# New static orders of stages for the five engines of a fused attention, delta-rule and feed-forward kernel

**Profiler page.** How to read it: one execution, slowest core, us unless ns; L and a number is a source line. 1 busy time by engine, 2 the same in 40 slices (tenths; PEclk the granted TensorE clock), 3 DMA queues, 4 the chain that set the end, 5 groups by cost and what they waited for, 6 DMA issues and landing times.

```text
span 354.5 us, 6495 instructions; the slowest of 8 cores (346.1 to 354.5 us)
## 1 busy us (share of the span) xinstructions
PE 299.4 (84%) x2414; PEld 240.5 (68%) x2414; DVE 240.3 (68%) x650; ACT 209.1 (59%) x520; POOL 153.5 (43%) x232
## 2 busy tenths in 40 slices
PE   7976994999786599798889989959897658899996
PEld 6755872647664278575669978638676557779886
DVE  2646899999888843684586877643399975637623
ACT  1251677696464577399787963646485908424623
POOL 5480504735888654421200488854003320093304
PEclk9999898799999955999899999995899969988887
DMA  7700531013313400011021032100719400700000
GB/s 169 246 22 3 131 108 59 2 60 123 114 61 118 165 16 3 1 61 59 0 62 60 2 109 93 37 0 4 273 31 319 144 23 2 193 15 2 0 3 30
DMA packets 7951, 25.88 MB, mean 73 GB/s; under 512 B 1712, under 2 KB 2224, under 8 KB 7440
## 3 DMA queue, kind: packets, MB, share of 16 engines
q1 hardware_dynamic: 7344, 24.10, 20.9%
q0 software_dynamic: 288, 1.11, 1.2%
q10 hardware_dynamic: 288, 0.26, 0.7%
HBM read 25.21 MB, written 0.26 MB: 72 GB/s over the span
## 4 chain that ended last, share of the span: by engine, by line
PE 32%; DVE 25%; POOL 19%; ACT 14%; issue 5%; DMA 4%; another core or an unknown queue 1%; DVEq 0%; SPq 0%; ACTq 0%; POOLq 0%
PE bank L645 30%; POOL lane_T L622 10%; POOL lane_p L619 9%; DVE cbuf L1519 4%; ACT L1128 3%; ACT diag_l L1128 3%; DVE Bm L1549 2%; DMA w_t<-in_wa 2%; DMA qu_s<-in_qu 2%; DVE qdif L1653 2%; DVE qm L1651 1%; DVE qdif L1655 1%; ACT up L1128 1%; ACT E L1128 1%; DVE go L1629 1%
## 5 line engine op out<-in xcount | busy, mean ns | idle before, releaser
L1519 DVE SCALAR_TENSOR_TENSOR cbuf<-bank,taps,cbuf 128x254 f32<-128x254 f32 (+2 forms) x192 | 75.6, 472 | 16.3 <-ACT cbuf L1128 16.3
L645 PE MATMUL bank<-xT,wraw 128*128 128x256 f32 x224 | 53.1, 385 | 4.7 <-DVE cbuf L1519 3.9
L645 PEld LDWEIGHTS bank<-xT,wraw 128*128 128x128 f32 x224 | 41.2, 191 | 13.8 <-issue 4.0
L619 POOL TENSOR_TENSOR lane_p<-diag_u,lane_T 128x31 f32<-128x31 f32 (+15 forms) x62 | 31.2, 503 | 36.9 <-DVE diag_u L1579 32.2
L1128 ACT ACTIVATE cbuf<-bank,taps 128x256 f32<-128x256 f32 x64 | 26.3, 475 | 25.8 <-PE bank L645 21.9
L622 POOL TENSOR_TENSOR lane_T<-lane_T,lane_p 128x31 f32<-128x31 f32 (+15 forms) x62 | 33.4, 539 | 4.9
L589 POOL TENSOR_TENSOR V<-upto_t,g_hi 128x512 fp32r<-128x512 f32 x16 | 16.6, 1040 | 37.0 <-PE bank L645 36.9
L645 PE MATMUL bank<-goT,wo 128*128 128x256 f32 x128 | 30.3, 388 | 1.7 <-ACT goT L1128 1.7
L645 PEld LDWEIGHTS bank<-goT,wo 128*128 128x128 f32 x128 | 24.3, 194 | 6.0 <-issue 2.8
L645 PE MATMUL bank<-wraw,xT 128*128 128x512 f32 x56 | 27.1, 617 | 0.8 <-DVE cbuf L1519 0.4
L645 PE MATMUL bank<-w_tok,Ue 128*128 128x128 f32 x128 | 18.2, 299 | 10.6 <-DVE go L1629 9.0
(11 more groups left out here) (275 smaller groups left out, 717.9 us busy)
## 6 DMA issues: line engine op xcount, KB each, us to landing
wraw<-in_pieces SPq DMA_DIRECT2D x24, 512.0 KB, 3.4
wo<-in_wo SPq DMA_DIRECT2D x8, 512.0 KB, 4.4
wg_s<-in_wg SPq DMA_DIRECT2D x1, 1024.0 KB, 4.9
wu_s<-in_wu SPq DMA_DIRECT2D x1, 1024.0 KB, 10.4
wd_s<-in_wd SPq DMA_DIRECT2D x1, 1024.0 KB, 8.7
qg_s<-in_qg SPq DMA_DIRECT2D x1, 768.0 KB, 4.0
qu_s<-in_qu SPq DMA_DIRECT2D x1, 768.0 KB, 5.6
qd_s<-in_qd SPq DMA_DIRECT2D x1, 768.0 KB, 7.0
```

Source lines behind the costliest of these rows:

```text
L619: pool.tensor_tensor(prod, lane_A[:, j + 1:BK, j:j + 1].broadcast_to([P, h, w]), lane_T[:, j:j + 1, 0:w].broadcast_to([P, h, w]), ALU.mult ...
L645: return pe.matmul(out_, lhsT, rhs, start=start, stop=stop)
L1519: i = dve.scalar_tensor_tensor(out=whole[:, h].rearrange("p (b t) -> p b t", b=NB)[:, :, back:S], in0=before[:, h].rearrange("p (b t) -> p ...
```

**Timings so far.**

| what | value |
|---|---|
| median of 3 runs (lowest to highest) | 356.38 us (353.69 to 362.72) |
| the profiled execution: its own time | 356.23 us |
| the profiled execution: its span on the slowest core | 354.5 us |
| TensorE busy | 299.4 us (84%) |
| VectorE busy | 240.3 us (68%) |
| ScalarE busy | 209.1 us (59%) |
| GpSimd busy | 153.5 us (43%) |
| chain that ended last, by engine | PE 32%, DVE 25%, POOL 19%, ACT 14%, issue 5%, DMA 4% |

**Reference program.**

```python
x = x + attn(cond(x, cond_1, Wq, Wk, Wv, Wo), W_qkv, ...)   # softmax attention, then gated delta rule
x = x + ffn(cond2(x, Wg, Wu, Wd, ..., itok), gate_w, ...)   # gated MLP with adapters, then fp8 FFN
...
mixed = silu(causal_conv(h @ W_qkv, conv_w))        # 16 key heads, 32 value heads of 128, 4 taps
z = h @ W_z
g = -exp(A_log) * softplus(h @ W_a + dt_bias)
decay = exp(tril(cumsum(g)[..., :, None] - cumsum(g)[..., None, :]))
A = tril(-(k_beta @ k.T) * decay, -1)
T = solve_triangular(eye - A, eye, lower=True)
u, w = T @ v_beta, T @ (k_beta * exp(g))
out = q * exp(g) @ state + tril(q @ k.T * decay) @ (u - w @ state)
core = out * rsqrt(mean(out * out) + EPS) * norm_w * silu(z)
return core @ W_out
```

**Modification.** The five order lists are replaced; no stage function, bank, buffer or wait is edited. Four things follow from the lists: which stage stands behind which on each engine; which pieces are split (0, 16 and 17 before, 0 alone after, with its low part on GpSimd rather than VectorE); which function ScalarE evaluates behind which, and so how often it loads a table; and the order of the loads. `adlo1` goes from GpSimd to VectorE. `p` is both halves of a projection, `pa` and `pb` are its halves.

```diff
@@ -45,41 +45,40 @@
 
 
 PE_ORDER = """
-ba1 p0 pa1 pb1 p2 gk0 p3 ss0 ss1 ea0 gk1 ea1 gk2 ea2 ss2 gk3 ss3 ea3 z0 z1 sqt0 v0 va1 vb1 va2 vt0 vb2 pa4 pb4 vt1 pa5
-vt2 pb5 p6 ss4 va3 vb3 za2 zb2 ya0 ya1 yb0 ss5 ea4 yb1 yc0 gk4 ea5 gk5 x0 pa7 pb7 u0 x1 ea6 o0 u1 ss6 z3 gk6 t0 ss7 o1
-x2 ea7 sqt1 yd3 gk7 wa0 wb0 vt3 t1 v4 u2 u3 o2 z4 va5 o3 vb5 wa1 wb1 t2 va6 wa2 wb2 vt4 vt5 vb6 t3 wa3 va7 vb7 za5 zb5
-za6 wb3 vt6 ya2 ya3 yb2 yb3 vt7 zb6 yc4 x4 u4 x5 o4 za7 x6 zb7 u5 yd7 t4 o5 wa4 u6 wb4 u7 o6 t5 o7 wa5 wb5 t6 wa6 wb6
-t7 wa7 wb7
+ba1 p0 pa1 pb1 p2 pa3 pb3 gk0 ea0 ea1 gk1 gk2 ea2 ss0 ss1 ss2 gk3 ea3 ss3 z0 za1 sqt0 zb1 va0 vb0 v1 p4 va2 vt0 vb2
+vt1 p5 p6 vt2 v3 za2 zb2 ya0 ya1 yb0 yb1 ea4 gk4 yc0 ea5 pa7 x0 gk5 ss4 pb7 ss5 ss6 u0 x1 ea6 o0 u1 z3 gk6 o1 ss7 t0
+sqt1 ea7 wa0 x2 gk7 wb0 vt3 t1 yd3 v4 u2 o2 u3 za4 zb4 va5 vb5 o3 t2 y1 v6 wa2 vt4 wb2 vt5 t3 va7 vb7 za5 wa3 vt6 zb5
+ya2 ya3 za6 yb2 yb3 vt7 wb3 yc4 x4 x5 u4 zb6 x6 za7 o4 yd7 zb7 u5 t4 o5 y4 u6 u7 t5 o6 wa5 wb5 o7 t6 y6 t7 wa7 wb7
 """
 
 ACT_ORDER = """
-hi0 beta0 tap_p0 tap_p1 silu_p0 tap_p2 silu_p1 sq0 sq1 tap_p3 silu_p2 dec0 sq2 silu_p3 sq3 dec1 dec2 diag0 sqr0 diag1
-dec3 diag2 silu_z0 diag3 silu_z1 tap_v0 tap_v1 silu_v0 silu_v1 tap_v2 tap_p4 keep0 silu_v2 silu_p4 tap_p5 silu_p5
-tap_p6 sq4 tap_v3 sq5 keep1 keep2 rya0 rya1 silu_z2 spread0 dec4 ryc0 silu_p6 hi16 ryd0 dec5 ryc1 silu_v3 tap_p7 ru0
-sq6 ryc2 ryd1 dec6 so0 silu_p7 sq7 diag4 ru1 silu_z3 hi17 so1 rt0 sqr1 ryd2 ryc3 dec7 ryd3 diag5 diag6 rt1 diag7
-tap_v4 keep3 ru2 so2 ru3 silu_z4 so3 tap_v5 silu_v4 rt2 silu_v5 tap_v6 rt3 keep4 silu_v6 tap_v7 keep5 keep6 silu_z5
-silu_v7 rya2 rya3 spread1 keep7 ryc4 ryd4 ryc5 ru4 ryc6 so4 ryd5 silu_z6 ryc7 ryd6 silu_z7 ru5 rt4 so5 ryd7 adapt0
-adapt1 ru6 so6 ru7 rt5 so7 rt6 rt7 adapt2 adapt3
+hi0 tap_p0 beta0 tap_p1 silu_p0 tap_p2 silu_p1 tap_p3 dec0 silu_p2 silu_p3 dec1 diag0 sq0 sq1 sq2 sq3 dec2 diag1 sqr0
+dec3 silu_z0 diag2 diag3 silu_z1 tap_v0 silu_v0 tap_v1 silu_v1 tap_p4 tap_v2 silu_p4 silu_v2 sq4 tap_p5 keep0 tap_p6
+silu_p5 tap_v3 silu_p6 keep1 keep2 rya0 rya1 silu_v3 silu_z2 dec4 spread0 ryc0 ryc1 sq5 ryd0 dec5 sq6 tap_p7 diag4 ru0
+dec6 ryd1 ryc2 so0 silu_p7 sq7 ru1 silu_z3 so1 sqr1 rt0 diag5 diag6 dec7 ryd2 ryc3 keep3 rt1 diag7 tap_v4 ryd3 ru2 so2
+silu_z4 ru3 tap_v5 so3 silu_v4 rt2 silu_v5 tap_v6 rt3 tap_v7 silu_v6 keep4 keep5 keep6 rya2 rya3 silu_v7 spread1 keep7
+ryc4 ryc5 ryd4 ryd5 silu_z5 ryc6 silu_z6 ru4 ryc7 ryd6 so4 silu_z7 ryd7 ru5 rt4 so5 adapt0 adapt1 ru6 rt5 so6 ru7 so7
+rt6 rt7 adapt2 adapt3
 """
 
 DVE_ORDER = """
-lo0 ba0 beta0 conv_p0 conv_p1 conv_p2 conv_p3 conv_p4 conv_p5 conv_p6 mask0 conv_p7 maskb0 mask1 maskb1 mask2 maskb2
-mask3 maskb3 norm0 lanes0 conv_v0 conv_v1 conv_v2 conv_v3 conv_v4 conv_v5 fac0 conv_p8 conv_p9 conv_p10 conv_p11
-conv_p12 conv_p13 conv_v6 unlane0 conv_v7 ryb0 ryb1 mask4 maskb4 mask5 maskb5 conv_p14 conv_p15 gate0 mask6 maskb6
-gate1 fac1 lo16 mask7 norm1 maskb7 conv_v8 conv_v9 lanes1 gate2 conv_v10 conv_v11 gate3 conv_v12 conv_v13 conv_v14
-conv_v15 unlane1 ryb2 ryb3 quant0 quant1 quant2 quant3 quant4 quant5 quant6 gate4 quant7 quant8 quant9 quant10 quant11
-quant12 quant13 gate5 quant14 quant15 gate6 gate7 quant16 adlo0
+ba0 conv_p0 conv_p1 beta0 conv_p2 conv_p3 conv_p4 conv_p5 conv_p6 conv_p7 mask0 maskb0 mask1 maskb1 mask2 maskb2 mask3
+maskb3 norm0 lanes0 conv_v0 conv_v1 conv_v2 conv_v3 conv_p8 fac0 conv_p9 conv_v4 conv_v5 conv_p10 conv_p11 conv_p12
+conv_p13 conv_v6 unlane0 conv_v7 ryb0 ryb1 mask4 maskb4 mask5 maskb5 conv_p14 conv_p15 gate0 mask6 maskb6 fac1 gate1
+mask7 maskb7 norm1 lanes1 conv_v8 conv_v9 gate2 conv_v10 conv_v11 gate3 conv_v12 conv_v13 conv_v14 unlane1 conv_v15
+ryb2 ryb3 quant0 quant1 quant2 quant3 quant4 quant5 quant6 quant7 quant8 gate4 quant9 quant10 quant11 gate5 quant12
+quant13 adlo1 quant14 gate6 gate7 adlo0 quant15 quant16
 """
 
 POOL_ORDER = """
-clear0 g0 g1 g2 g3 g4 g5 g6 g7 g8 solve0 g9 spread0 g10 g11 clear1 g12 g13 g14 g15 lo17 solve1 spread1 gather0 adlo1
-adlo2 adlo3 hold7
+lo0 g0 g1 g2 g3 g4 g5 g6 g7 g8 clear0 solve0 spread0 g9 g10 g11 g12 g13 clear1 g14 g15 solve1 spread1 gather0 adlo2
+adlo3 hold7
 """
 
 LOAD_ORDER = """
-piece0 piece1 piece2 piece3 piece4 wo0 piece5 piece6 piece7 piece8 piece9 piece10 piece11 piece12 piece13 piece14
-piece15 piece16 piece17 wo1 piece18 piece19 piece20 wo2 wo3 piece21 piece22 piece23 float0 wo4 wo5 weight0 weight1
-down0 wo6 wo7 small0 weight3
+piece0 piece1 piece2 piece3 piece4 piece5 piece6 piece7 piece8 piece9 piece10 piece11 piece12 piece13 wo0 piece14 wo1
+piece15 piece16 piece17 piece18 piece19 wo2 wo3 piece20 piece21 piece22 float0 piece23 wo4 wo5 weight0 weight1 down0
+wo6 wo7 weight3 small0
 """
 
 
```

**Predicted.** It took the chain of waits through ScalarE and VectorE into the second substitution as the bound, with TensorE often waiting there. 356.4 - 4 - 2.6 + 2 = 352, about 1 us more from other loads and copies: 351 us, range 343 to 359.

**Effect.** The kernel now needs 7.4% less time.

The changed kernel takes 328.81 us (median of 4 runs, 328.35 to 337.64) against 357.81 us of the kernel before (median of 4, 353.69 to 362.72). The ratio is 0.9257 with a 95% interval of 0.9172 to 0.9342: 7.4% faster, some 29 us. Forecast were 351 us and a range of 343 to 359.

A forecast was written before the change was run, and what follows sets the result against it.

The forecast's parts named there:

- the sum: Whole kernel: 356.4 - 4 - 2.6 + 2 = 352 us, then about 1 us more from other loads and copies: 351.
- three moves: Before the second substitution: lanes1 ahead of two convolutions (4 us), four fewer table loads (2.6), two pieces plain (2 lost).
- a loss of 1 us: Behind the second substitution: TensorE finds room for only 4 of the 5 us by which it starts earlier.
- The second turn into lanes stood behind two convolutions: VectorE: lanes1 ahead of conv_v8 and conv_v9 starts the second substitution about 5 us earlier, 4 of them counted.
- ScalarE loads its tables four times less: ScalarE: 13 Exp/Silu switches become 9, 5.1 us of loads go, two loads (2.6 us) counted as on the path.
- The split of two pieces costs TensorE 2 us more in plain form: TensorE: at most 1 us more per plain piece, 2 in all, against some 3 us of copies and subtractions off other engines.
- An earlier end of the substitution finds room behind it, but not all of it: TensorE after the second substitution: busy 30.20 of 40 us between 280 and 320 us, so 4 of 5 us count.
- The way to slower: VectorE's convolutions stretch the second substitution's 62 steps and come late, TensorE runs dry: 364 us; slower by over 2%: 0.11.

**Why the prediction was wrong.**

The main cause of the 29 us is the stretch between the two substitutions on GpSimd. It shrank from 75.1 to 56.4 us on the slowest core, 18.7 us, some 5 of them with the clock, because less stands in front of the second substitution in the static orders. With the new orders up to that point and the old ones behind it the kernel took 337.59 us against 355.26. With the old ones up to it and the new ones behind, no gain shows in the time (360.48 against 358.11), though the part behind was 5.6 us shorter on the median of the 8 cores. The step from 337.59 to 328.81 us, some 9, belongs to the new orders behind the point and, for 2.7 us of it, to one product of TensorE (yd3, of the inverse of the first four groups) that the kernel of 337.59 us still ran ahead of the transposes on which the second substitution waits.

The step that failed is the sum. Of the way to the second substitution it priced three moves, at 5.6 us together, and put all other moves in the lists at nothing. The three measured 12.3 us in the stretch that ends there, on the median core, and the whole change 18.4. Behind the second substitution the sum expected a loss of 1 us, and the runs showed a gain of 4.8 on the median core. Of that gain 3.7 to 4.7 us went when one stage, adlo1, was given back to GpSimd.

- *The second turn into lanes stood behind two convolutions, and moving it ahead saves 4 us on the path.* The mechanism was right and the size nearly: with this move alone the stretch was 64.3 instead of 70.6 us on cores of like clock, and the median core's span 4.7 us shorter.
- *ScalarE loads its tables four times less, 5.1 us, of which two loads are on the path.* Here the sum was too small. All four came out of the stretch between the substitutions, which held seven loads before and holds three now, in a run of ScalarE with little rest, and the same edit took two Silu stages of 1.15 us out of it. Alone it brought 4.6 us there, 2.4 us in the median core's span. The forecast read one load on the chain of waits, at 148.17 us. The whole chain holds three of the four that went, also those at 151.18 and 159.07. By the Trainium skill, "ScalarE: Activation LUTs", section "What ACT_TABLE_LOAD costs", a load takes about 1283 ns and a drain about 1380 ns more, which would make 10.6 us (an estimate) of the four. The load of 1283 ns agrees with this trace. The drain does not show, and the measurement decides: a copy ended at 148.15, the load ran from 148.17 and the next Exp started at 149.46.
- *The split of two pieces costs TensorE 2 us more in plain form and frees the others.* A split piece took 2.96 us (188.05 to 191.01 in the kernel before), a plain one 3.72: 0.8 us each, so 2 us was slightly too much. Together with the two moves above, this took 12.3 us from the stretch on the median core, part of it the clock. The forecast's terms for the three come to 5.6 (4 + 2.6 + 1 - 2). What the plain form alone brings was not measured.
- *An earlier end of the substitution finds room behind it, but not all of it.* Right for the three moves alone, where 2.8 of 12.3 us came back behind the second substitution. Wrong for the whole change, which shortened that part as well: from the second turn back to the MLP it took 68.6 instead of 74.3 us on the slowest core, with TensorE busy for 61.5 of them instead of 59.2. The 30.20 of 40 us that the forecast read between 280 and 320 us lie mostly in that part.
- *What the forecast left out.* The diff moved adlo1, the subtraction that makes the low part of an adapter weight, from GpSimd to VectorE, and set the gates (norm and gate of a group's output) at other places among VectorE's quantisation steps, and the sum had no term for either. The trace of the kernel before showed it: at 281 to 286 us four VectorE steps on 128x8 elements took 1.2 us each instead of 0.17, while GpSimd ran adlo1, and TensorE waited 6.65 us for the gate behind them. With adlo1 alone back on GpSimd the changed kernel's median core was 4.7 us slower in the profiled executions, and its time 340.18 us against 332.62 on the same chip. Where just one pair of cores had a low clock in either kernel, it was 340.21 against 337.60, so some 3 us of these 8 are its cost at like clocks. The rest goes with a pair of cores at a low clock, late before adlo1 runs, so that adlo1 causes it is not shown. What the places of the gates bring was not measured. By the Trainium skill, "GPSIMD Engine Reference", section "1. Specifications", GpSimd shares its SBUF interfaces with VectorE and contends with its instructions of two SBUF inputs or in a 2-port mode. The trace agrees for two inputs: 1.76 us became 2.71.
- *The clock was taken as fixed.* Before, core 1 had 0.86 in the stretch between the substitutions, 0.80 at the end, and 42.5 us for the MLP and FFN that took 40.0 on most other cores of the same execution and 39.2 at 0.99 after. Two other cores of the kernel before had 0.93 in the same stretch and went through it in 70.6 and 69.8 us, 5 us quicker. So of the 18.7 us some 5 go with the clock and 13.8 (70.2 to 56.4) do not. The metric gained 29 us where the median core's span gained 22 in the profiled executions, and the forecast had no term for this; on another chip the two kernels took 358.11 and 332.62 us.
- *The way to slower did not come:* from the turn to the turn back it is 39.3 us in both kernels, with the two convolutions now beside GpSimd's 62 steps.

Open: which orders take the time from the first turn to the second from 103.5 us (with those three moves) to 97.4. In the kernel with the new orders up to the second substitution, the old place of yd3 alone cost 2.7 us there; the rest is not divided. Part of TensorE's new order, without yd3's new place, brought nothing on top of the three moves (103.6). Open is also why a pair of cores falls to the lower clock less often in the changed kernel.

**What to carry to other kernels.**

When one serial stage on a slow engine gates the rest, list for every engine what stands in front of its start in program order, and price each entry, table switches included; a static list can hold many microseconds there that no single row of the profile names. Price every stage that a diff moves between engines, GpSimd above all: look for tiny VectorE instructions that take a microsecond instead of a fifth of one. And judge an edit by the median over the cores beside the slowest core, since the three moves (the turn ahead of two convolutions, two Silu stages ahead, two pieces plain), worth 6 us on the median core, showed as 1.5 us in the time, and look at the granted clocks before you call a difference an effect of the edit.

**What the runs showed of the hardware.**

TensorE's clock drops right after it has stood idle at the turn back, in both kernels. Core 1 of the kernel before, in stretches of 4 us: length, busy time (and instructions) of TensorE, its weight loads, VectorE, ScalarE and GpSimd, granted clock, DMA share, GB/s:

```profile
120.00:124.00 4.00, 0.52 (x21) 0.45 (x22) 4.00 (x5) 0.58 (x2) 2.04 (x3) 1.00 0.68 226
124.00:128.00 4.00, 4.00 (x146) 3.74 (x142) 1.65 (x5) 1.99 (x4) 3.28 (x2) 0.57 0.11 40
128.00:132.00 4.00, 3.87 (x59) 2.58 (x56) 2.07 (x3) 3.92 (x6) 0.34 (x1) 0.50 0.02 4
...
140.00:144.00 4.00, 4.00 (x16) 2.94 (x15) 2.91 (x10) 1.31 (x2) 1.88 (x2) 0.80 0.01 2
```

0.50 is the lower of its two levels, 1.2 GHz. TensorE was busy for 0.52 of 4 us, then ran at the lower level from about 124 to 141 us although it was busy nearly all the time. On core 3 of the same execution the clock was back at 1.00 from 132 us on, and its second turn into lanes started at 192.3 us, that of core 1 at 196.6. In the changed kernel core 1 was busy for 0.72 of the 4 us from 120 us on and had a clock of 0.64, 0.50 and 0.58 in the next three stretches.

A short wait has its price in the clock too. With adlo1 back on GpSimd, TensorE waited 2.21 us for a gate instead of 0.72 (core 6), and its granted clock in the 4 us behind it was 0.61 instead of 1.00.

In proportion, VectorE's smallest instructions suffer most from GpSimd: beside a GpSimd subtraction on 128x512 elements an instruction of 0.16 us took 1.23, whereas one of 1.75 us took 2.53.
